# Query and key pieces of the first octets made octet by octet, one projection moved into the attention steps, maxima split on GpSimd

## The edit

The first half of batch 0's pieces (heads 0 to 15) is made in two parts of 8 heads, so that the pieces of octet 0 are complete before those of octet 1 are begun. The second query tile of batch 1 is no longer projected ahead of the first step, but in steps 0 to 2, and the other projections of batch 1 move by one or two steps. The two operations that split the maxima go from VectorE to GpSimd, at the head of the next step; the sign that they carried goes to the fixed rows of the keys (1.0 becomes -1.0). The split of the output weights' second half moves from ahead of the steps to steps 2 and 3 (ScalarE) and 4 and 5 (GpSimd), and the table load of the exponentials to step 3.

```diff
-FIRST = ((2, 1, 3), (3, 4, 3), (4, 7, 4), (5, 11, 4))
-DENSE = [("proj", m, 0, (0, 1, 4, 5, 0, 1)[m], -1, 0) for m in range(6)] + [("proj", t, 1, 6 + t, -1, 0) for t in range(NT)]
+FIRST = ((2, 3, 3), (3, 6, 3), (4, 9, 3), (5, 12, 3))
+DENSE = [("proj", m, 0, (0, 1, 4, 5, 0, 1)[m], -1, 0) for m in range(6)] + [("proj", 0, 1, 6, -1, 0), ("proj", 1, 1, 7, 0, 3)]
...
-HALF0_STEPS = ({5: [0], 6: [1], 7: [2], 8: [3]}, {8: [0], 9: [1], 10: [2], 11: [3]})
+HALF0_STEPS = ({6: [0], 7: [1], 8: [2], 10: [3]}, {8: [0], 9: [1], 10: [2], 11: [3]})
 HALF1_STEPS = ({}, {0: [0], 1: [1], 2: [2], 3: [3]})
-SECOND_Q = (2, 3)
+SECOND_Q = 3
+LATE_W = (2, 3)
...
-        def pieces(n, half):
-
-            return QS2 if (n, half) == (0, 1) else QS
-
-        def slots(n, m, half, at):
+        def heads_of(n, part):
+
+            return slice(*((0, OCT), (OCT, 2 * OCT), (2 * OCT, H))[part]) if n == 0 else slice(part * 2 * OCT, (part + 1) * 2 * OCT)
+
+        def piece_no(n, part, m):
+
+            return (12 + (n - 1) * 8 if n else 0) + part * 4 + m
+
+        def slots(n, m, part, at):
...
             a, t = divmod(m, NT)
-            return pieces(n, half)[:, a, t, :].rearrange("p (h k d) -> p h k d", k=8, d=D)[:, :, at, :]
+            h = heads_of(n, part)
+            return (QS2 if (n, part) == (0, 2) else QS)[:, a, t, :].rearrange("p (h k d) -> p h k d", k=8, d=D)[:, h.start % 16:(h.stop - 1) % 16 + 1, at, :]
...
-            def rest(n, half, m):
-
-                pool.wait_ge(S["hi"], n * 8 + half * 4 + m + 1)
-                nc.gpsimd.tensor_tensor(rotated(m, half), rotated(m, half), slots(n, m, half, slice(PIECE1, PIECE1 + 1)), ALU.subtract).then_inc(S["rest"], 1)
-
-            def third_piece(n, half, m):
-
-                pool.wait_ge(S["mid"], n * 8 + half * 4 + m + 1)
+            def rest(n, part, m):
+
+                pool.wait_ge(S["hi"], piece_no(n, part, m) + 1)
+                nc.gpsimd.tensor_tensor(rotated(n, m, part), rotated(n, m, part), slots(n, m, part, slice(PIECE1, PIECE1 + 1)), ALU.subtract).then_inc(S["rest"], 1)
+
+            def third_piece(n, part, m):
+
+                pool.wait_ge(S["mid"], piece_no(n, part, m) + 1)
                 at = (Q_AT, K_AT)[m // NT][2]
-                nc.gpsimd.tensor_tensor(slots(n, m, half, at), rotated(m, half), slots(n, m, half, slice(PIECE2, PIECE2 + 1)), ALU.subtract).then_inc(S["lo"], 1)
+                nc.gpsimd.tensor_tensor(slots(n, m, part, at), rotated(n, m, part), slots(n, m, part, slice(PIECE2, PIECE2 + 1)), ALU.subtract).then_inc(S["lo"], 1)
...
                 nc.gpsimd.affine_select(own, own, [[0, 4], [1, P]], ALU.is_ge, zero, base=0, channel_multiplier=-1).then_inc(S["cut"], 1)
+
+            def max_pieces(g):
+
+                pool.wait_ge(S["mx"], OCT * g + OCT)
+                pool.wait_ge(S["pads"], 3)
+                wait(pool, "mt_t", g - 1)
+                r, slot = g % 2, max_slots(g % 2)
+                nc.gpsimd.tensor_copy(slot[:, :, 0, :], nb[:, r, :, :]).then_inc(S["mp0"], 1)
+                pool.wait_ge(S["mp0"], g + 1)
+                nc.gpsimd.tensor_tensor(slot[:, :, 1, :], nb[:, r, :, :], slot[:, :, 0, :], ALU.subtract).then_inc(S["mp"], 1)
...
             nc.gpsimd.tensor_copy(fixed[1][:, :, :, SROWS:P], fixed[0][:, :, :, SROWS:P]).then_inc(S["pads2"], 1)
-            rest(0, 0, 0)
-            rest(0, 0, 1)
-            third_piece(0, 0, 0)
-            rest(0, 0, 2)
-            third_piece(0, 0, 1)
-            rest(0, 0, 3)
-            third_piece(0, 0, 2)
-            third_piece(0, 0, 3)
+            for part in range(2):
+                for m in (0, 2):
+                    rest(0, part, m)
+                    rest(0, part, m + 1)
+                    third_piece(0, part, m)
+                    third_piece(0, part, m + 1)
             for m in range(2 * NT):
-                rest(0, 1, m)
+                rest(0, 2, m)
                 if m:
-                    third_piece(0, 1, m - 1)
-            third_piece(0, 1, 3)
-            wo_lo(8)
-            wo_lo(9)
+                    third_piece(0, 2, m - 1)
+            third_piece(0, 2, 3)
...
                 b, s = divmod(g, PAIRS)
+                if g % 4 == 0 and 0 < g <= NP:
+                    max_pieces(g // 4 - 1)
+                if g in (4, 5):
+                    wo_lo(4 + g)
...
-            def first_piece(n, half, m):
+            def first_piece(n, part, m):
...
                 act.wait_ge(S["rope"], n * 4 + m + 1)
-                if half or n == 1:
-                    for i in range(2) if n else ():
-                        act.wait_ge(S[f"stk{i}{m}"], 16 * (n + half))
-                else:
+                if n == 1 or (n and part):
                     for i in range(2):
-                        wait(act, f"stk{2 + i}{m}", 16 * n)
-                if (n, half) == (0, 1):
+                        act.wait_ge(S[f"stk{i}{m}"], 16 * (n + part))
+                elif n:
+                    for i in range(2):
+                        act.wait_ge(S[f"stk{2 + i}{m}"], 16 * n)
+                if (n, part) == (0, 2):
...
                 at = (Q_AT, K_AT)[m // NT][0]
-                nc.scalar.activation(slots(n, m, half, at), rotated(m, half).broadcast_to((P, H // 2, 3, D)), ACT.Copy).then_inc(S["hi"], 1)
-
-            def second_piece(n, half, m):
-                act.wait_ge(S["rest"], n * 8 + half * 4 + m + 1)
+                nc.scalar.activation(slots(n, m, part, at), rotated(n, m, part).broadcast_to((P, (H // 2 if n or part == 2 else OCT), 3, D)), ACT.Copy).then_inc(S["hi"], 1)
+
+            def second_piece(n, part, m):
+                act.wait_ge(S["rest"], piece_no(n, part, m) + 1)
                 at = (Q_AT, K_AT)[m // NT][1]
-                nc.scalar.activation(slots(n, m, half, at), rotated(m, half).broadcast_to((P, H // 2, 2, D)), ACT.Copy).then_inc(S["mid"], 1)
+                nc.scalar.activation(slots(n, m, part, at), rotated(n, m, part).broadcast_to((P, (H // 2 if n or part == 2 else OCT), 2, D)), ACT.Copy).then_inc(S["mid"], 1)
...
                 act.wait_ge(S["stt"], p + 1)
-                if p == 0:
-                    act.wait_ge(S["wo_lo"], 2)
+                if p in (2, 3):
+                    act.wait_ge(S["wo_lo"], p - 1)
...
             second_piece(0, 0, 0)
+            second_piece(0, 0, 1)
             first_piece(0, 0, 2)
-            second_piece(0, 0, 1)
             first_piece(0, 0, 3)
+            first_piece(0, 1, 0)
             second_piece(0, 0, 2)
-            nc.scalar.activation(table[:, :], ident[:, 0:1], ACT.Sigmoid)
             second_piece(0, 0, 3)
+            first_piece(0, 1, 1)
+            second_piece(0, 1, 0)
+            first_piece(0, 1, 2)
+            second_piece(0, 1, 1)
+            first_piece(0, 1, 3)
...
                 values(0, t, t)
+            second_piece(0, 1, 2)
+            second_piece(0, 1, 3)
             for m in range(2 * NT):
-                first_piece(0, 1, m)
+                first_piece(0, 2, m)
                 if m:
-                    second_piece(0, 1, m - 1)
-            second_piece(0, 1, 3)
+                    second_piece(0, 2, m - 1)
+            second_piece(0, 2, 3)
             sine(1, 0, 6)
-            sine(1, 1, 7)
-            w_hi(8)
-            w_hi(9)
...
                     evacuate(item)
+                if g in LATE_W:
+                    w_hi(8 + LATE_W.index(g))
+                if g == LATE_W[1]:
+                    nc.scalar.activation(table[:, :], ident[:, 0:1], ACT.Sigmoid)
...
                     last.then_inc(S["mx"], 1)
-
-            def max_pieces(g):
-
-                dve.wait_ge(S["mx"], OCT * g + OCT)
-                dve.wait_ge(S["pads"], 3)
-                wait(dve, "mt_t", g - 1)
-                r, slot = g % 2, max_slots(g % 2)
-                nc.vector.tensor_scalar(slot[:, :, 0, :], nb[:, r, :, :], -1.0, None, ALU.mult).then_inc(S["mp0"], 1)
-                dve.wait_ge(S["mp0"], g + 1)
-                nc.vector.scalar_tensor_tensor(out=slot[:, :, 1, :], in0=nb[:, r, :, :], scalar=-1.0, in1=slot[:, :, 0, :],
-                                               op0=ALU.mult, op1=ALU.subtract).then_inc(S["mp"], 1)
...
             for h in range(OCT):
-                nc.vector.memset(own[:, :, :, h, SROWS + h:SROWS + h + OCT + 1:OCT], 1.0)
+                nc.vector.memset(own[:, :, :, h, SROWS + h:SROWS + h + OCT + 1:OCT], -1.0)
...
                     maximum(g)
-                    if g % 4 == 3:
-                        max_pieces(g // 4)
...
                     octet_to_channels((g - LAG_PV - 4) // 4)
-                if g - 1 in SECOND_Q:
-                    rotate(1, SECOND_Q.index(g - 1), 6 + SECOND_Q.index(g - 1))
+                if g == SECOND_Q:
+                    rotate(1, 0, 6)
...
                         dense(item, c)
-            for item in DENSE[2 * NT:4 * NT]:
+            for item in DENSE[2 * NT:4 * NT - 1]:
```

(13 more changed lines are left out.)

## The computation

```python
xq = rotary_pos_emb((x @ wq.T).reshape(B, T, n_heads, hd))
xk = rotary_pos_emb((x @ wk.T).reshape(B, T, n_heads, hd))
xv = (x @ wv.T).reshape(B, T, n_heads, hd)
scores = jnp.einsum('bqhd,bkhd->bhqk', xq, xk) * scale
scores = jnp.where(causal[None, None], scores, NEG_INF)
probs = jax.nn.softmax(scores.astype(jnp.float32), axis=-1).astype(xq.dtype)
out = jnp.einsum('bhqk,bkhd->bqhd', probs, xv).reshape(B, T, C)
x = _layernorm(x + out @ wo.T)
x = _layernorm(x + ffn(x))        # gate, up, silu, truncation to int8, down
```

## The kernel as it stood

| What | Before |
|---|---|
| median of 3 runs | 370.69 us (369.81 to 371.96) |
| the profiled execution's own time | 370.38 us |
| its span in the trace | 368.7 us |
| mean granted TensorE clock | 0.987 |
| busy share: TensorE (PE), VectorE (DVE), ScalarE (ACT), GpSimd (POOL) | 94%, 70%, 55%, 46% |
| share of the chain that ended last: PE, DVE, POOL, ACT, DMA | 76%, 7%, 6%, 4%, 2% |
| ScalarE busy from 20 to 30 us | 9.77 us |
| starts of four successive matmuls of the projection ahead of step 0 | 27.72, 27.96, 28.19, 28.42 us |
| PE busy from 70 to 100 us | 10.00 us in each 10 us |

### Its profile

One profiled execution on the slowest core, in us unless ns is written; L12 is line 12 of the kernel. 1 busy time (PEld: TensorE's weight loads), 2 busy tenths in 40 slices (PEclk: granted clock), 3 DMA queues, 4 the chain that ended last, 5 costly groups with the idle time before them and its releaser, 6 DMA issues.

```text
span 368.7 us, 6774 instructions
## 1 busy us (share of the span) xinstructions
PE 346.9 (94%) x2236; PEld 264.0 (72%) x2236; DVE 258.3 (70%) x896; ACT 201.8 (55%) x323; POOL 170.9 (46%) x210
## 2 busy tenths in 40 slices
PE   8998789999999979989999999999999999999992
PEld 5885456677776646766676688888888888878882
DVE  5847878777789986877547487766555556457876
ACT  5896476968758675775444624554354454221220
POOL 4478366765849474984555411270444322121011
PEclk9999699999999999999999999999999999999998
DMA  7959938596664948759300400122221101001111
GB/s 270 376 104 208 195 55 165 98 147 123 120 112 95 173 94 207 123 110 238 98 7 20 163 0 1 59 86 85 85 85 45 41 28 30 0 0 60 57 57 57
DMA packets 79983, 37.56 MB, mean 102 GB/s; under 512 B 68688, under 2 KB 73168, under 8 KB 79952
## 3 DMA queue, kind: packets, MB, share of 16 engines
q1 hardware_dynamic: 77072, 35.08, 41.0%
q10 hardware_dynamic: 2880, 2.10, 2.7%
HBM read 17.24 MB, written 2.10 MB: 52 GB/s over the span
## 4 chain that ended last, share of the span: by engine, by line
PE 76%; DVE 7%; POOL 6%; issue 4%; ACT 4%; DMA 2%; ACTq 1%; POOLq 0%; DVEq 0%
PE bank L964 8%; PE bank L965 7%; PE bank L966 7%; PE st_pair L965 5%; PE st_pair L964 5%; PE st_pair L966 5%; PE s_pair L964 5%; PE s_pair L965 5%; PE s_pair L966 5%; PE bank L1091 5%; DVE SM L753 3%; PE st_pair L1074 3%; PE bank L1202 3%; PE bank L1203 3%; DMA QT<-MT 2%
## 5 line engine op out<-in xcount | busy, mean ns | idle before, releaser
L753 DVE CUSTOM_DVE_ANT_0 SM<-s_pair,K 128x128 bf16<-128x128 f32 (+1 forms) x172 | 52.3, 351 | 21.9 <-PE s_pair L1059 21.6
L544 ACT ACTIVATE PTS<-st_pair 128x768 f32<-128x768 f32 x64 | 51.8, 809 | 26.3 <-PE st_pair L1075 25.3
L352 POOL TENSOR_TENSOR GL<-gu_raw,GH 128x1024 fp32r<-128x1024 f32 x11 | 27.0, 2451 | 54.2 <-ACT GH L584 54.2
L390 POOL TENSOR_SCALAR_AFFINE_SELECT PTS<-PTS 128x512 f32<-128x512 f32 x64 | 40.9, 645 | 10.2 <-ACT PTS L544 10.1
L675 ACT ACTIVATE f_a<-f_c 128x512 f32<-128x512 f32 x22 | 13.9, 632 | 55.8 <-DVE f_c L889 55.8
L753 DVE CUSTOM_DVE_ANT_0 SM<-bank,K 128x128 bf16<-128x128 f32 x84 | 26.4, 352 | 12.1 <-PE bank L1059 12.0
L372 POOL TENSOR_TENSOR RQ<-RQ,QS 128x256 f32<-128x256 f32 x32 | 22.9, 715 | 25.2 <-ACT QS L518 24.8
L1074 PE MATMUL st_pair<-QT 113*128 113x256 bf16 x128 | 28.3, 274 | 4.7 <-ACT PTS L544 4.4
L964 PE MATMUL st_pair<-YH,GH 128*128 128x512 f32 x80 | 31.2, 390 | 0.0
L965 PE MATMUL st_pair<-YL,GH 128*128 128x512 f32 x80 | 31.1, 389 | 0.0
L966 PE MATMUL st_pair<-YH,GL 128*128 128x512 f32 x80 | 31.1, 389 | 0.0
(11 more groups left out here) (154 smaller groups left out, 949.6 us busy)
## 6 DMA issues: line engine op xcount, KB each, us to landing
gu_raw<-wgu SPq DMA_DIRECT2D x11, 512.0 KB, 4.2
w_raw<-wqkvo SPq DMA_DIRECT2D x6, 512.0 KB, 9.0
wd_raw<-wd SPq DMA_DIRECT2D x11, 256.0 KB, 3.2
RES<-x SPq DMA_DIRECT2D x4, 512.0 KB, 5.0
out<-o SPq DMA_DIRECT2D x7, 256.0 KB, 2.0
XR<-xT SPq DMA_DIRECT2D x3, 512.0 KB, 6.6
w_raw<-wqkvo ACTq DMA_DIRECT2D x4, 256.0 KB, 4.2
QT<-QS SPq DMA_TRANSPOSE x64, 3.3
```

The costliest lines, as they stand in the source:

```text
L352: nc.gpsimd.tensor_tensor(GL[:, slot, :], gu_raw[:, raw, :], GH[:, slot, :].bitcast(F32), ALU.subtract).then_inc(S["gu_lo"], 1)
L390: nc.gpsimd.affine_select(own, own, [[0, 4], [1, P]], ALU.is_ge, zero, base=0, channel_multiplier=-1).then_inc(S["cut"], 1)
L544: nc.scalar.activation(PTS[:, r:r + 2, 0:SW], st_pair[:, :, 0:SW], ACT.Sigmoid, scale=-1.0).then_inc(S["pr"], 1)
L753: last = nc.vector.tensor_tensor_reduce(out=SM[:, (2 * p + half) % 3, cols], in0=bS[(2 * p + half) % 3][:, cols], in1=above, scale=1.0, sc ...
```

## Measured

Faster: a run takes 0.61% less time than it did.

| | before | changed |
|---|---|---|
| median of 20 runs each, on the same chip | 371.17 us (369.81 to 373.31) | 369.01 us (367.2 to 371.3) |
| ratio, 95% interval | | 0.9939 (0.9921 to 0.9956) |
| the profiled execution's own time | 370.38 us | 368.46 us |
| its span | 368.7 us | 366.7 us |
| mean granted clock | 0.987 | 0.990 |

A forecast was written before the change was run, and what follows sets the result against it. The prediction took VectorE, held by GpSimd, not TensorE, to limit batch 0's first steps; 3.0 + 2.5 + 1.5 - 1.0 - 1.5 = 4.5 us gained gave 366.2 us, range 362.5 to 370.3 us.

The forecast's parts named there:

- the splits are held, and not busy: Octet 0's two splits on VectorE, 1.00 and 2.29 us, held by GpSimd's subtractions; moving them removes about 3.0 us.
- The hold and the clock loss behind it: First steps of batch 0: about 3.0 us of held splits, plus 2.5 of 3.4 us lost to the lower clock.
- the clock would come back: Granted clock, 0.91 from 30 to 40 us and 0.75 to 50 us: most of the loss, 2.5 us, goes.
- The early start: Ahead of step 0: half-size pieces end 2.5 us earlier, one 2.8 us projection leaves; counted as 1.5 us gained.
- Later pieces for octet 1: Octet 1's pieces come later, their transposes queued behind; a cost of about 1 us.
- Maxima that wait for GpSimd: Maxima wait for GpSimd's order of work; a cost of about 1.5 us over 16 octets.
- From 70 us on TensorE is busy without gaps, so a gain made earlier should reach the end.: From 70 us on, TensorE has no gaps, so the forecast 4.5 us gained earlier should reach the end.

## Looking back

### Why the prediction was half right

The main cause of the measured outcome: in the kernel before, VectorE's two splits of the first octet's maxima were held by two GpSimd subtractions (those of the output weights) until 37.77 us, and the granted clock fell after the gap this made on TensorE. With nothing but one wait in the kernel before, which puts the subtractions behind the splits, the kernel takes 367.14 us instead of 371.09, ratio 0.9888 (0.9863 to 0.9913). The changed kernel removes the same hold but ends at 0.9939 (0.9921 to 0.9956), because its other parts give about half of that back.

Below, the lead at a pair is how much earlier ScalarE starts the exponential of this pair of heads than in the kernel before (64 pairs, eight heads to an octet). The rows of an octet are its turned maxima, which ScalarE copies and a DMA transfer of 64 KB writes to where TensorE reads them.

- That the splits are held, and not busy, was right. On VectorE they took 1.00 and 2.29 us beside the subtractions and 0.17 us each ahead of them, with the same operands. The Trainium skill says in "SBUF — State Buffer", section "Who interferes with whom", that a VectorE instruction with two SBUF inputs contends with a GpSimd instruction that reads SBUF; the second split has two SBUF inputs, and by that rule the trace agrees, 2.29 us against 0.17.
- The size of this term was too high. The hold and the clock loss behind it were priced at 3.0 + 2.5 = 5.5 us; with both removed by the one wait alone the lead is 4.2 us from the first pair on, and the time falls by 3.95 us.
- That the clock would come back was right. Its mean was 0.91 from 30 to 40 us and 0.75 from 40 to 50 us before, and is 1.00 in both stretches in the changed kernel and in the one with the wait alone. TensorE's listed waits from 20 to 70 us fell only from 6.0 us in sum to 4.8 us, while at pair 8 the changed kernel leads by 3.64 us, so I put most of this lead on the clock; that is argued and not shown, as no run separates clock from idle time.
- The early start was priced at 1.5 us. Octet 0's pieces end at 23.10 us instead of 25.07, 2.0 us earlier where 2.5 were forecast, and the first matmul of the scores comes 1.6 us earlier, but nothing of it is left at pair 8: with the early start kept and the splits back on VectorE the lead there is 3.82 us, and in the kernel with the wait alone, which starts as late as before, it is 4.23 us. The projection taken out ahead of the first step comes back within the steps, and the first transposes, not TensorE, now set the start (1.07 us of waiting). The early start and the weights and table load that were moved with it are together worth nothing at pair 8 by these runs; no run has the early start alone.
- Later pieces for octet 1 were priced at 1 us; TensorE waits 0.89 us for their transposes, 0.52 us before, so 0.4 us more.
- Maxima that wait for GpSimd were priced at 1.5 us, spread over 16 octets. TensorE's matmuls waited only 0.5 us for the splits themselves. What they cost came by another way, at one place, and that is the step that failed: "From 70 us on TensorE is busy without gaps, so a gain made earlier should reach the end." It was read from 70 to 100 us alone; in the kernel before TensorE is busy only 7.25 us from 130 to 140 us. And a busy TensorE did not keep the gain safe: between pairs 14 and 16 the lead falls from 3.40 to 1.63 us. GpSimd makes octet 4's split 1.5 us after the last maximum, the rows go out at 73.37 us, 0.02 us ahead of the 512 KB load of the last sequence, and both take 6.3 us to land; TensorE waits 1.60 us for the rows. With the load held back until the rows had landed, the rows took 2.5 us, the lead passed that place unchanged and the kernel took 367.3 us, ratio 0.9901 (0.988 to 0.9921). That the collision comes from GpSimd's lateness is supported from both sides. With the splits back on VectorE in the changed kernel the rows go out 0.37 us ahead of the load, TensorE does not wait, the lead is 3.92 us and the kernel takes 367.67 us (366.06 to 369.57). With the splits on GpSimd and the late weights alone in the kernel before, the rows again go out 0.02 us ahead of the load and land after 6.1 us, TensorE waits 1.45 us, and 1.6 us of lead go at the same place. These are readings of one execution each: the runs with the splits back on VectorE spread enough that they need not all escape the collision, and their interval, 0.9893 to 0.995, overlaps that of the changed kernel. The kernel with the one wait loses a gain late as well: 0.9 of its 4.2 us go where the rows of octet 8 land after 4.5 us instead of 2.6; why they took so long stays open.
- A cost that the prediction did not have: ScalarE's moved weights and table load stand ahead of its copy of octet 0's turned maxima. In the changed kernel the copy starts at 36.69 us, behind a table load of 1.28 us, though TensorE had turned the maxima by 35.92 us, and TensorE later waits 1.69 us for the rows. With the splits and the late weights alone in the kernel before, the copy started 1.6 us after TensorE was done and the rows went out at 38.71 us instead of 37.33 with the one wait. That kernel took 369.72 us, 2.6 us more than the one wait; in its trace the clock at half speed from 50 to 52 us and the collision with the load add to this, and the run does not share the 2.6 us out among them.

So 3.40 us of the forecast 4.5 us were there at pair 14, and half of them were lost behind the point from which the forecast thought them safe. That the sum came near up to that point is in part luck: the gains were priced 2.8 us too high (5.5 and 1.5 us, for 4.2 us and about nothing), and the costs, 2.5 us, took only 0.8 us by then (4.2 less 3.4).

### What to carry to other kernels

When two short operations on one engine take many times their usual time and end exactly when a neighbour's long ones end, first try to move the neighbour's by one wait; moving the short ones to the neighbour's own queue makes them wait there behind everything else. A gain is not safe because the engine that sets the pace is busy later on: list the transfers of the following stage with their issue times in the old trace, and ask which of them will move by how much. Here the load moved 3.77 us earlier and the rows ahead of it only 3.51 us, and a small write just ahead of a big load can land with the load. Before adding up parts of a change, ask which part alone would reach the same point.

### What the runs showed of the hardware that was not expected

The time in which a 64 KB write of maxima rows lands was up to two and a half times as long when a 512 KB load was issued on another queue just behind it: 0.02 us ahead it took 6.3 us in the changed kernel, as long as the load's own 6.3 us, and 6.1 us, with 6.2 for the load, in the kernel before with the splits on GpSimd and the late weights alone; 0.28 us ahead 2.9 us, in the kernel before and in the one with the single wait; 0.37 us ahead 4.0 us, with the splits back on VectorE in the changed kernel; with the load held back 2.5 us. The Trainium skill says in "DMA: Bandwidth & Descriptors", section "Queues, rings and completion order", that a semaphore increment lands only after every earlier write of that DMA engine, across its queues. The rows and the load landing together at 0.02 us fits that rule, though no run here shows that it is the cause. The order 2.9 us at 0.28 us, 4.0 us at 0.37 us shows that the distance at issue alone does not fix the time.

VectorE's row maxima, which read PSUM and one SBUF operand, were not held by the same GpSimd subtractions: in the kernel before the two forms took about 0.28 and 0.42 us beside the first of them, from 33.04 to 34.4 us, as they did elsewhere.
